# A four-layer graph network with mixtures of experts: count products and one-hots, the order of gathers and scatters, norms by tile, and unit loops written out

## The edit

Counts: the columns past 500 are one matmul of 125 instead of two of 63 and 62; the one-hots have eight buffers each instead of three; the register with the block of a tile is read two tiles ahead. The place one-hots of every fourth tile are made on VectorE. The first GATv2 layer issues two gathers and then two scatters. Norms go tile by tile, and most are measured where `X` is last written; the graph parts of layers 1 to 3 add their result to `X` as they evacuate it, with the bias added ahead. The work on `C` in layer 2 stands behind the norm. The loop over units is written out for its 12 units on every engine, each under an `If`.

```diff
+NC = 8
+NOT_NORMS = (6, 7, 9)
             def rsqrt(n):
-                pool.wait_ge(s_var, n + 1)
-                pool.tensor_tensor(rstd[:], var[:], mhalf[:], ALU.pow).then_inc(s_rstd, 1)
+                if n in norms:
+                    for t in range(T):
+                        pool.wait_ge(s_mom, T * norms.index(n) + t + 1)
+                        pool.tensor_tensor(rstd[:, t:t + 1], var[:, t:t + 1], mhalf[:, t:t + 1], ALU.pow)\
+                            .then_inc(s_root, 1)
...
-                for i in range(ES + LAG):
-                    if i < ES:
-                        gathers(i)
-                    if g == 0 and i == LAG:
-                        pool.wait_ge(s_zeroed, LOGITS0)
-                    if i >= LAG:
-                        scatter(i - LAG, g)
+                if g == 0:
+                    for i in range(0, ES + LAG, 2):
+                        for k in (i, i + 1):
+                            if k < ES:
+                                gathers(k)
+                        if i == LAG:
+                            pool.wait_ge(s_zeroed, LOGITS0)
+                        for k in (i - LAG, i + 1 - LAG):
+                            if 0 <= k < ES:
+                                scatter(k, 0)
...
-            with pool.Fori(1, NU) as u:
-                with pool.If(u < units):
+            for u in range(1, NU):
+                with pool.If(units > u):
                     unit_store(u)
...
-                    pe.wait_ge(s_q, t + 1)
+                    wait(pe, s_q, t - t // 4)
...
+                c, then = block(0), block(1)
                 for i in range(ES):
-                    c = pe.value_load(chunk[0:1, i:i + 1], min_val=0, max_val=T - 1)
                     pe.wait_ge(s_oh, i + 1)
                     if i % 4 == 3:
                         pe.wait_ge(s_ohs, i // 4 + 1)
                     for out, a, b in ((PS[0:R, 0:T, 0:500], 0, 500),
-                                      (PS[0:R, 5, 0:T * 63].rearrange("p (c n) -> p c n", c=T), 500, 563),
-                                      (PS[0:R, 6, 0:T * 62].rearrange("p (c n) -> p c n", c=T), 563, N)):
-                        mm = pe.matmul(out[:, bass.ds(c, 1), :].rearrange("p o n -> p (o n)"), oht[i % 3][:, 0:R],
-                                       ohs[i % 3][:, a:b], start=False, stop=i == ES - 1, skip_group_check=True)
+                                      (PSz[0:R, T * 512:T * 512 + T * P].rearrange("p (c n) -> p c n", c=T)[:, :, 0:R], 500, N)):
+                        mm = pe.matmul(out[:, bass.ds(c, 1), :].rearrange("p o n -> p (o n)"), oht[i % NC][:, 0:R],
+                                       ohs[i % NC][:, a:b], start=False, stop=i == ES - 1, skip_group_check=True)
                     mm.then_inc(s_ohu, 1)
+                    c, then = then, block(i + 2) if i + 2 < ES else None
...
+            def moments(t, src):
+                for half in range(2):
+                    ins = dve.bn_stats(stats[:, t, half, :], src[0:R, t, half * 384:(half + 1) * 384])
                 link(ins)
-                for t in range(T):
-                    ins = dve.bn_aggr(mv[:, t, :], stats[:, t].rearrange("p h s -> p (h s)"))
-                link(ins)
-                dve.tensor_scalar(var[:], mv[:, :, 1], LN_EPS, None, ALU.add).then_inc(s_var, 1)
-                dve.wait_ge(s_rstd, n + 1)
-                for t in range(T):
+                link(dve.bn_aggr(mv[:, t, :], stats[:, t].rearrange("p h s -> p (h s)")))
+                dve.tensor_scalar(var[:, t:t + 1], mv[:, t, 1:2], LN_EPS, None, ALU.add).then_inc(s_mom, 1)
+
+            def layer_norm(n, src, dst, tr=None, w=None, b=None, width=D, measured=False):
+
+                ahead = 2
+                for t in range(0 if measured else ahead):
+                    moments(t, src)
+                for t in range(T):
+                    if not measured and t + ahead < T:
+                        moments(t + ahead, src)
+                    dve.wait_ge(s_root, T * norms.index(n) + t + 1)
...
                     wait(dve, s_pm, t - NB + 1)
+                    if t % 4 == 0:
+                        dve.tensor_scalar(ohq[t % NB], iota16[:, 0:P], place_in[:, t:t + 1], None, ALU.is_equal)
...
+                    if onto_x:
+                        dve.scalar_tensor_tensor(out=o, in0=i, scalar=scale, in1=o, op0=ALU.mult, op1=ALU.add)\
+                           .then_inc(s_out, 1)
+                        if head == h - 1:
+                            dve.wait_ge(s_out, every + s + 1)
+                            moments(t, X)
...
-            attend(3)
-            add_to_x(2)
+            attend(3, onto_x=True)
```

More of the change, by code:

```diff
@@ L172, in build @@
         dinv = sb("dinv", [R, T])
+        degv = sb("degv", [R, T])
+        degr = sb("degr", [R, T])
         dots = sb("dots", [P, EU, 8])
@@ L230, in build @@
                for b in range(NB)]
-        oht = [O[:, k, GW:GW + 63].bitcast(BF16) for k in range(3)]
-        ohs = [PTz[:, 400 * k:400 * k + (N + 1) // 2].bitcast(BF16) for k in range(3)]
+        oht = [O[:, k // 2, GW + 64 * (k % 2):GW + 64 * (k % 2) + 63].bitcast(BF16) for k in range(NC)]
+        ohs = [(Wz[:, 320 * k:320 * k + 313] if k < 6 else PTz[:, 320 * (k - 6):320 * (k - 6) + 313]).bitcast(BF16)
+               for k in range(NC)]
         gs = [WB[:, u * GW:(u + 1) * GW] for u in range(EU)]
@@ L304, in build @@
         s_rstd = sem("rstds_ready")
+        s_mom = sem("row_variances_ready")
+        s_root = sem("row_rstds_ready")
         s_rows = sem("rows_ready")
@@ L545, in _ @@
             unit_loads(0)
-            with sp.Fori(1, NU) as u:
-                with sp.If(u < units):
+            for u in range(1, NU):
+                with sp.If(units > u):
                     unit_loads(u)
@@ L590, in _ @@
         def _(pool):
+            norms = [n for n in range(ROOTS) if n not in NOT_NORMS]
             def rsqrt(n):
-                pool.wait_ge(s_var, n + 1)
-                pool.tensor_tensor(rstd[:], var[:], mhalf[:], ALU.pow).then_inc(s_rstd, 1)
+                if n in norms:
[3 more added lines that the diff above has]
+                            .then_inc(s_root, 1)
+                else:
+                    pool.wait_ge(s_var, NOT_NORMS.index(n) + 1)
+                    pool.tensor_tensor(degr[:] if n == 9 else rstd[:], degv[:] if n == 9 else var[:], mhalf[:], ALU.pow)\
+                        .then_inc(s_rstd, 1)
             LAG = 6
@@ L621, in edges @@
                     pool.wait_ge(s_sorted, 1)
-                for i in range(ES + LAG):
-                    if i < ES:
-                        gathers(i)
-                    if g == 0 and i == LAG:
-                        pool.wait_ge(s_zeroed, LOGITS0)
-                    if i >= LAG:
-                        scatter(i - LAG, g)
+                if g == 0:
[8 more added lines that the diff above has]
+                                scatter(k, 0)
+                else:
+                    for i in range(ES + LAG):
+                        if i < ES:
+                            gathers(i)
+                        if i >= LAG:
+                            scatter(i - LAG, 1)
             pool.memset(NEG[:], 0.0).then_inc(s_zero, 1)
@@ L708, in count_edges, with block @@
                               skip_group_check=True)
+                def block(i):
+                    return pe.value_load(chunk[0:1, i:i + 1], min_val=0, max_val=T - 1)
+                c, then = block(0), block(1)
                 for i in range(ES):
-                    c = pe.value_load(chunk[0:1, i:i + 1], min_val=0, max_val=T - 1)
                     pe.wait_ge(s_oh, i + 1)
@@ L982, in mixture0 @@
                 unit(0)
-                with pe.Fori(1, NU) as u:
-                    with pe.If(u < units):
+                for u in range(1, NU):
+                    with pe.If(units > u):
                         unit(u)
@@ L1115, in place_onehots, with place_gap @@
             def place_onehots(a, b):
-                def place_gap(t):
-                    wait(act, s_q, t - 1)
-                    act.activation(qgap[t % 2], iota16[:, 0:P], ACT.Abs, bias=place_in[:, t:t + 1], scale=-1.0)\
+                def place_gap(k, t):
+                    wait(act, s_q, k - 1)
+                    act.activation(qgap[k % 2], iota16[:, 0:P], ACT.Abs, bias=place_in[:, t:t + 1], scale=-1.0)\
                        .then_inc(s_qg, 1)
+                mine = [t for t in range(ET) if t % 4]
                 if a == 0:
                     act.wait_ge(s_place, 1)
[L1124 to L1128, removed]
+                    place_gap(0, mine[0])
+                for k, t in enumerate(mine):
+                    if not a <= t < b:
+                        continue
+                    if k + 1 < len(mine):
+                        place_gap(k + 1, mine[k + 1])
+                    act.wait_ge(s_qg, k + 1)
                     wait(act, s_pm, t - NB + 1)
```

(122 more changed lines are left out.)

## What the kernel has to compute

```python
# layer 0, graph: GATv2 twice, 8 heads of 96 and then 1 head of 768
fs = (x @ Ws + bs).reshape(-1, H, D); fd = (x @ Wd + bd).reshape(-1, H, D)
logits = einsum('ehd,hd->eh', leaky_relu(fs[src] + fd[dst], 0.2), attn)
alpha = exp(logits - segment_max(logits)[dst]) / segment_sum(...)[dst]
out = elu(segment_sum(alpha[:, :, None] * fs[src], dst))
# layer 0, feed-forward: top 2 of 8 experts, 768 -> 3072 -> 768
# layer 1, graph: GAT twice (8 heads of 128, 1 head of 768); feed-forward: quantised "bit" layer
# layer 2, graph: average over neighbours scaled by degree**-0.5; feed-forward: 6 experts of width 96
# layer 3, graph: GAT twice (4 heads of 192); feed-forward: 8 experts of 768 x 768
```

## The kernel as it stood

| | before |
|---|---|
| median of 3 runs | 3849.41 us (3843.6 to 3849.78) |
| time of the profiled execution | 3852.81 us |
| its span in the profile | 3851.0 us |
| mean granted clock of TensorE | 0.859 |
| TensorE matmul busy | 2851.4 us (74%) |
| VectorE busy | 2177.6 us (57%) |
| ScalarE busy | 1282.1 us (33%) |
| GpSimd busy | 699.0 us (18%) |
| gathers of source rows, line 600 | 322, 981 ns each |
| scatters of logits to the first table, line 613 | 242, 994 ns each |

### Its profile

How to read it: one execution, slowest core, us unless ns; L and a number is a source line. 1 busy time by engine, 2 the same in 40 slices (tenths; PEclk the granted TensorE clock), 3 DMA queues, 4 the chain that set the end, 5 groups by cost and what they waited for, 6 DMA issues and landing times.

```text
span 3851.0 us, 42522 instructions
## 1 busy us (share of the span) xinstructions
PE 2851.4 (74%) x13261; PEld 2138.8 (56%) x13262; DVE 2177.6 (57%) x4736; ACT 1282.1 (33%) x2035; POOL 699.0 (18%) x716
## 2 busy tenths in 40 slices
PE   6777655686686657445988889985785669786898
PEld 4444333346454333235887788882663445566898
DVE  7645766666544444256876666674765433666431
ACT  5733222225113222113654455550541110234110
POOL 0001656551047766101000000001000000000000
PEclk9856999978799988666999999997897689888899
DMA  8001444447435566106765555553000010100221
GB/s 279 30 1 34 117 123 126 125 122 233 188 97 157 143 127 135 48 1 199 246 221 177 177 198 176 183 201 131 1 13 11 29 38 0 62 13 26 76 79 38
DMA packets 92653, 421.30 MB, mean 109 GB/s; under 512 B 26323, under 2 KB 26579, under 8 KB 87139
## 3 DMA queue, kind: packets, MB, share of 16 engines
q1 hardware_dynamic: 47142, 255.96, 19.7%
q0 software_dynamic: 45296, 162.38, 15.6%
HBM read 366.29 MB, written 51.96 MB: 109 GB/s over the span
## 4 chain that ended last, share of the span: by engine, by line
PE 47%; issue 19%; DVE 12%; DMA 11%; POOL 7%; ACT 3%; SPq 0%; POOLq 0%; DVEq 0%; ACTq 0%
PE PS L777 7%; PE PS L1016 7%; PE PS L921 6%; DMA logits<-lgr,key 5%; PE PS L936 5%; PE PS L824 4%; POOL WB L600 4%; PE PS L744 3%; PE PS L717 3%; DMA WB<-src_rows,idx 3%; PE PS L923 3%; PE PS L939 2%; POOL logits L613 2%; PE PS L877 1%; PE PS L997 1%
## 5 line engine op out<-in xcount | busy, mean ns | idle before, releaser
L744 PE MATMUL PS<-O,WB 125*128 x1288 | 561.5, 563 | 323.1 <-ACT PS L1150 263.1
L1150 ACT COPY PS<-WB 128x776 f32<-128x776 f32 x322 | 260.5, 809 | 814.4 <-DMA WB<-src_rows,idx 655.6
L744 PEld LDWEIGHTS PS<-O,WB 125*128 125x128 f32 x1288 | 240.1, 207 | 484.6 <-issue 408.5
L921 PE MATMUL PS<-urowsT,w1s 128*128 128x384 f32 (+2 forms) x1164 | 375.7, 386 | 86.3 <-issue 65.5
L777 PE MATMUL PS<-WB,XT 128*125 128x384 f32 (+1 forms) x1120 | 380.3, 501 | 15.2 <-DMA WB<-in_L_gnn_Wos 13.3
L600 POOL DMA_INDIRECT WB<-src_rows,idx x322 | 315.7, 981 | 336.3 <-DVE idf L1482 128.5
L936 PE MATMUL PS<-hid,w2s 128*128 128x384 f32 (+2 forms) x1152 | 340.6, 364 | 0.5 <-DVE hid L1858 0.5
L613 POOL DMA_INDIRECT logits<-lgr,key x242 | 240.6, 994 | 415.1 <-DVE lgr L1573 234.0
L777 PEld LDWEIGHTS PS<-WB,XT 128*125 128x125 f32 x1120 | 210.3, 189 | 177.4 <-issue 31.2
L923 PE MATMUL PS<-urowsT,w1s 128*128 128x192 f32 (+2 forms) x1164 | 306.0, 263 | 0.0
L824 PE MATMUL PS<-F,PT 125*125 125x96 f32 (+3 forms) x1500 | 291.8, 347 | 9.8 <-DVE O L1647 9.5
(11 more groups left out here) (315 smaller groups left out, 4591.8 us busy)
## 6 DMA issues: line engine op xcount, KB each, us to landing
XN<-in_L_ffn_w SPq DMA_DIRECT2D x98, 769.0 KB, 4.5
PB<-in_L_ffn_w SPq DMA_DIRECT2D x97, 768.0 KB, 5.7
logits<-NEG SPq DMA_DIRECT2D x8, 1367.2 KB
WB<-logits SPq DMA_DIRECT2D x5, 2187.5 KB
slot_rows<-WB POOLq DMA_DIRECT2D x13, 768.0 KB, 29.8
slot_outs<-WB POOLq DMA_DIRECT2D x12, 768.0 KB, 55.1
C<-in_L_ffn_expert_w SPq DMA_DIRECT2D x8, 1152.0 KB, 5.5
NEG<-in_L_ffn_expert_w SPq DMA_DIRECT2D x8, 1152.0 KB, 6.5
```

The lines of the kernel that those rows point to most:

```text
L744: mm = pe.matmul(zw[i % 3][:, half, :], ohT[i % 2], O[0:R, bass.ds(c, 1), half * (GW // 2):(half + 1) * (GW // 2)] .rearrange("p o n -> p ...
L921: pe.matmul(both(q % 2, columns), w1s[:, g % 2, 0, w:w + P], urowsT2[:, :, k * TU:k * TU + columns], start=k == 0, stop=False)
L1150: act.copy(zw[i % 3], gs[u].rearrange("p (a c) -> p a c", a=2)).then_inc(s_gc, 1)
```

## Forecast, written ahead of the run

The prediction took each changed stage to bound the end where it stands. Counts 50, moving edges 12, edge layer -15, norms 70 and units 35 sum to 152 us less, 3697 us, range 3630 to 3765.

## Timing with the edit

The kernel now needs 1.6% more time.

| | before | changed |
|---|---|---|
| median | 3850.98 us (10 runs) | 3915.34 us (9 runs, 3901.82 to 3923.5) |
| ratio to before | | 1.0159, 95% interval 1.0137 to 1.0181 |
| span of the profiled execution | 3851.0 us | 3921.1 us |
| mean granted clock | 0.859 | 0.841 |

A forecast was written before the change was run, and what follows sets the result against it.

The forecast's parts named there:

- edge layer: First edge layer: paired gathers and scatters take 7.1 us against about 6.6 for two tiles; 0 to 40 us more, 15 taken.
- strongest rival: Paired scatters expose a full landing, 161 us; skipped units cost several us each, counts stay one-hot-bound: 3900 us; slower 0.03.
- Norms: Norms: three graph parts adding onto X save some 15 us each, others 2 to 6, counts' work about 8: 70 us less.
- Counts: Count loop: one matmul and weight load fewer and the early register read take 0.3 off each of 161 tiles: 50 us less.
- Moving the edges: Moving edges: fewer ScalarE one-hots leave TensorE the limit, a round near 10.4 from 11.6 us: 12 us less over ten rounds.
- Units: Unit loop written out: seven returns with 6.83 us of issue make 48; branches and skipped code stay, so 35 us less.

## Afterwards

### Why the prediction was wrong

**The main cause of the outcome is the order of two gathers and then two scatters in the first edge layer.** It costs about 130 us, of which the layer itself shows 130.3 (662.1 in place of 531.8 us): with it undone, the changed kernel took 3795.3 us in place of 3915.3, and is then 1.7% faster than the kernel before; put alone into the kernel before, it made 3986.8 us of 3855.5. A tile of edges takes 4.13 us in place of 3.3.

The prediction named this mechanism and mis-sized it, and that is the step that failed. It took 3.3 us from the first scatter of a pair to the second and 3.8 us from the second to the next pair, at most 40 us more in all, and entered 15 without giving a reason for going below its own figure. The second time measured 3.86 us, as worked out: the issue of two gathers and two short gaps cover that flight. The first measured 4.2 to 4.4 us. In the kernel before a scatter stands behind one gather, and one that waited for it started 3.3 us after it, 2.52 until the landing and some 0.8 until the start. Behind two, it landed 3.45 us after it started, against 2.52 before at the same time, and nothing was left for GpSimd to do meanwhile:

```profile
621.85 3.45 DMA logits<-lgr,key
...
629.93 3.61 DMA logits<-lgr,key
```

Two runs separate the parts. With odd tiles sent to a second table that nothing reads, so that no scatter waits for the one just issued, a pair took 5.17 us and the kernel 3702.5 us (one run): the wait is the cost. With gathers of half the bytes the landing fell to 2.12 us and the pair to 6.75 us, near the 6.6 us of two tiles before: the length of the wait comes from the bytes of the gathers ahead in the queue. The Trainium skill ("DMA: Bandwidth & Descriptors", Anatomy of one DMA — SWDGE (gpsimd) path) puts the fixed cost of such a DMA at about 2.0 us, most of it until the write is confirmed. The 2.12 us behind short gathers agree with that total, but GpSimd is busy with the scatter for 1.00 us of them, so at most 1.1 are left for the confirmation; the 3.45 us hold what stands ahead as well.

The prediction had named the landing as its strongest rival, at 1 us more a tile, which was nearly met (0.8), and given slower a chance of 0.03. It had joined two conditions to it, that skipped units cost several us each and that the counts gain nothing; the three gaps at skipped units come to 9.7 us together, and the counts did gain, so the time of 3900 us named there is near the measured one for other reasons. This term alone does not turn the sign: with 130 in place of 15 us the sum would still be 37 us less. The terms below make the rest.

**Norms: 70 us less were forecast, and the part of the spans that holds them is 10 us shorter.** Adding onto `X` while TensorE works was to save some 15 us in each of three graph parts, and this held in two; the third, in layer 3, is not placed. In layer 1, the way from the last linear products of the graph part to the bit layer fell from 157.3 to 145.0 us. Where the graph part of layer 2 adds onto `X` as it evacuates, the way from its last run of products to the router's fell from 46.0 to 30.6 us (from 3129.67 to 3175.71 us before, from 3212.49 to 3243.04 after), the 15 us forecast. But terms were left out. First, its bias now comes ahead of the products, and the clamp and the logarithm of the counts with it, so that these products start 51.7 us after those of the linear layer instead of 41.0. Of the 10.7 us, 2.7 lie in the linear products, which take 41.4 us at a granted clock of 0.94 where they took 38.7 at 1.00, and 8.0 behind them. Moving the work on the counts behind the norm gave less, 7.0 us: from the end of the bit layer's products to the linear ones it is 13.1 us in place of 20.1. Behind the linear products stand these rows and a gap of 2.6 us:

```profile
3169.09 4.35 DVE X L1758 x5
...
3173.47 1.80 DVE NEG L1547
```

Second, statistics taken before a section is announced as ended hold back the next load of weights. Before, they ran under that load. In the changed kernel the five tiles are added and measured in turn, and only then is the load issued:

```profile
2730.68 0.94 DVE X L1958
2731.64 1.03 DVE stats L1415 x2
...
2734.34 14.39 DMA WB<-in_L_gnn_W
```

Before, the load began 13.6 us after the picks' DMA (2631.48 to 2645.06), now 20.8 us (2713.58 to 2734.34). With gathers and scatters alternating again, measuring three norms behind the announcement brought the kernel from 3795.3 to 3772.6 us. In it the linear products of layers 2 and 3 took 38.7 and 39.0 us at a clock of 1.00, in place of 41.7 and 42.1 at 0.93. The prediction had read 4.71 us of statistics on the path in the graph part of layer 2, and priced the other norms after it; behind the large mixture they ran beside a load of 14 us and were not on the path.

**Counts: 50 us less were forecast, 26 came.** The early register read and one matmul fewer were to take 0.3 us off 1.08 us a tile. Measured over 161 tiles it was 0.16, 0.92 us a tile in place of 1.08: the busy time fell only from 0.83 to 0.78 us, with the same 625 columns and the clock at 1.2 GHz in both, and the gap between tiles from about 0.25 to 0.14 us in the mean. Which part of the change took off what was not tried alone.

**Moving the edges: 12 us less were forecast, 1 came.** The prediction took a round of 11.6 us, down to 10.4, for all ten. In the kernel before, only the later rounds took 11.6; two early ones took 10.4 and 10.5 us, VectorE's own round being 10.4. TensorE's linear products, in the timeline:

```profile
56.75 7.97 PE L777 MATMUL PS<-WB,XT 128*125 128x384 f32 x24
67.12 7.97 PE L777 MATMUL PS<-WB,XT 128*125 128x384 f32 x24
...
112.47 7.93 PE L777 MATMUL PS<-WB,XT 128*125 128x384 f32 x24
124.08 7.93 PE L777 MATMUL PS<-WB,XT 128*125 128x384 f32 x24
```

ScalarE gave up a quarter of its one-hots, but VectorE took them on, and it sets the pace now: in the chain of waits of the changed kernel next to nothing but VectorE stands between these two rows, and a round takes 11.0 us.

```profile
100.21 0.97 DVE W L1569
...
111.24 0.97 DVE W L1569
```

So the early rounds are slower and the later ones faster. Between 36 and 154 us VectorE is busy 108.75 of 118 us, where it was busy 102.49 of 119. The prediction looked for the next limit at TensorE and did not add up VectorE's round.

**Units: 35 us less were forecast.** Alone on the kernel before, the written-out loops gave 31 us; within the whole change the mixture is 22.6 us shorter. This step held. In the chain of the changed kernel four gaps put down to issue at the start of a unit are 4.7 to 5.6 us, where five at a return of the loop were 6.8 to 8.1: it shrank and did not go, and one of 10.3 us is among them. In return, gaps of 3.8, 2.7 and 3.2 us stand between the last unit's output and the picks, where the loop had nine of 0.12 us and one of 0.95 behind the store of 3.8 us; they lie where the units that are not run are skipped.

```profile
2689.65 3.76 issue
2693.47 2.68 issue
2696.21 3.24 issue
```

The terms missed by about 115 us (edge layer), 60 (norms), 24 (counts), 11 (moving) and 12 (units in place), 222 us together, against 218 us between forecast and result. The range of 3630 to 3765 us, like the chance of 0.95 for faster, treated the sign of the sum as safe, though one term went through a serial wait repeated 161 times and 1 us there is 161 us.

### What to carry to other kernels

Where a chain of DMAs waits for each one's landing, put other work of the issuing engine into every flight, and count each flight by what stands ahead of it in the queue: the flight behind a batch is longer and has nothing to hide it. When work is moved ahead of a signal that starts a load, it is off the path it was on and onto the load's; measure both paths before counting it as gained. Before a gain per round is multiplied by the rounds, look whether all rounds are as long as the one that was read. When an engine is relieved, sum up the round of the engine that takes over, not only that of the one that seemed next.

### What the runs showed of the hardware

- A scatter of 128 rows of 32 bytes landed 2.1 us after it started at the least. It took 2.4 us in the median with one gather of 128 rows of 3.1 KB ahead of each, mostly 3.3 to 3.8 us behind two, and 2.12 us behind two of half that size.
- Units written out in place of a loop gave 31 us. What fills the gaps at a unit's start, 6.8 to 8.1 us with the loop and 4.2 to 6.4 us with these loops alone written out, was not tried, nor what fills those of 2.5 to 3.8 us where units are skipped.
- The same 120 linear products took 38.7 us at a granted clock of 1.00 and 41.4 to 42.1 us at 0.93 to 0.94. Measuring the three norms behind the announcement brought them from the second to the first in layers 2 and 3.
- A root of one column per partition took GpSimd 834 ns where one of five columns took 1175 ns, so that five single ones take 4.2 us of GpSimd in place of 1.2.
